# 32 product tiles with the batch on the partitions, summed along rows by ScalarE, GpSimd and VectorE

## The edit

Of the 124 tiles, 32 are computed the other way round. For such a tile TensorE loads 64x128 of `e_pair` (128 elements of the batch of one field) as weights and streams four pieces of `w` (512 columns) past them, so the batch lies on the partitions and eight partner fields of 64 numbers along the free side. A group of four such tiles, one for each quarter of the batch, stands in place of four tiles of before; there are eight groups, in blocks 9 and 11 to 15. VectorE multiplies them by the gathered rows of blocks 4 to 7 or 8 to 11, which are kept in `kept`. The sums over 64 numbers are then taken along the free side: 21 tiles by ScalarE with 16 activations each that have an accumulated output, 10 by GpSimd with six halving adds each, and one by a reduction of VectorE. The sums land in `z_rows_sb`, which TensorE turns with four transposes after the last tile into the fourth bank of `z`. ScalarE's row sums stand three tiles behind in its order, after the copies of that place. The 92 other tiles go as before; they use six slots of their own (`column_prod`), and the 32 use four (`row_prod`). The columns summed by TensorE now fill three banks, and the bursts come when eight of them are ready and four tiles have passed. The gathers of the last blocks no longer wait for a slot, since each block has rows of its own. The tiles of both kinds are mixed within a block as `block_tiles` says, and the transposes of blocks 7 to 15 stand 2 to 6 tiles ahead of the block.

```diff
@@ -32,29 +32,87 @@
     return [(side, 2 * k + side, (2 * j, 2 * j + 1)) for side in range(2)]
-TILES = [(k, j) for k in range(NK)
-         for j in list(range(k // 2 * 2)) + ["cross"] * (k % 2) + ["last"] * (k % 4 == 3)]
-UNITS = [tile_units(k, j) for k, j in TILES]
-FIRST = [sum(t[0] < k for t in TILES) for k in range(NK + 1)]
-FIRST_UNIT = [sum(map(len, UNITS[:m])) for m in range(len(TILES) + 1)]
-UNIT_AT = [(m, side) for m in range(len(TILES)) for side, _, _ in UNITS[m]]
-NT = len(TILES)
-NU = FIRST_UNIT[NT]
-CHUNKS = [0, 4] + list(range(8, NT, 8)) + [NT]
-CHUNK_OF = [max(n for n, first in enumerate(CHUNKS) if first <= m) for m in range(NT)]
-P_SLOTS = 8
-U_SLOTS = 3
-ROW_SLOTS = 11
 HOT_BLOCKS = 3
 HOT = 2 * HOT_BLOCKS
 HOT_ROWS = 1000
 HC = 8
-ID_SLOTS = [0, 1, 2, 8, 9, 10]
+PIECES = [(k, j) for k in range(NK)
+          for j in list(range(k // 2 * 2)) + ["cross"] * (k % 2) + ["last"] * (k % 4 == 3)]
+PIECE_AT = {piece: n for n, piece in enumerate(PIECES)}
+NW = len(PIECES)
+KEPT = [range(4, 8), range(8, 12)]
+KEPT_BLOCKS = [k for blocks in KEPT for k in blocks]
+KEPT_FIELDS = 8
+SUM_BY = {
+    (9, 0): ["act", "dve", "act", "act"],
+    (11, 0): ["act", "act", "act", "act"],
+    (12, 1): ["act", "act", "pool", "act"],
+    (13, 0): ["pool", "act", "act", "pool"],
+    (13, 1): ["pool", "act", "act", "pool"],
+    (14, 0): ["act", "pool", "act", "pool"],
+    (14, 1): ["act", "act", "pool", "act"],
+    (15, 1): ["act", "pool", "act", "pool"],
+}
+Z_AT = {group: 2 * KEPT_FIELDS * n for n, group in enumerate(SUM_BY)}
+PAD = {9: 3, 10: 1, 11: 2, 12: 2, 13: 2, 15: 5}
+def block_tiles(k):
+    sets = [n for b, n in SUM_BY if b == k]
+    columns = [j for j in range(k // 2 * 2) if not any(j in KEPT[n] for n in sets)]
+    columns += ["cross"] * (k % 2) + ["last"] * (k % 4 == 3)
+    in_rows = [("rows", n, t) for n in sets for t in range(BT)]
+    tiles = list(columns)
+    for n, tile in reversed(list(enumerate(in_rows))):
+        tiles.insert(n * len(columns) // (len(in_rows) + PAD.get(k, 0)), tile)
+    return tiles
+TILES = [(k, j) for k in range(NK) for j in block_tiles(k)]
+NT = len(TILES)
+FIRST = [sum(t[0] < k for t in TILES) for k in range(NK + 1)]
+IN_ROWS = [isinstance(j, tuple) for _, j in TILES]
+PLACE = [sum(IN_ROWS[i] == IN_ROWS[m] for i in range(m)) for m in range(NT)]
+OF_KIND = {kind: [m for m in range(NT) if IN_ROWS[m] == kind] for kind in (False, True)}
+ROWS_SUM = {m: SUM_BY[TILES[m][0], TILES[m][1][1]][TILES[m][1][2]] for m in range(NT) if IN_ROWS[m]}
+ROWS_COUNT = {m: sum(ROWS_SUM[i] == ROWS_SUM[m] for i in ROWS_SUM if i <= m) for m in ROWS_SUM}
+ROWS_LAST = {e: sum(x == e for x in ROWS_SUM.values()) for e in ("act", "dve", "pool")}
+UNITS = [[] if IN_ROWS[m] else tile_units(k, j) for m, (k, j) in enumerate(TILES)]
+FIRST_UNIT = [sum(map(len, UNITS[:m])) for m in range(NT + 1)]
+UNIT_AT = [(m, n) for m in range(NT) for n in range(len(UNITS[m]))]
+NU = FIRST_UNIT[NT]
+CHUNKS = [0, 4] + list(range(8, NW, 8)) + [NW]
+CHUNK_OF = [max(n for n, first in enumerate(CHUNKS) if first <= m) for m in range(NW)]
+C_SLOTS = 6
+R_SLOTS = 4
+U_SLOTS = 3
+OTHERS = [k for k in range(HOT_BLOCKS, NK) if k not in KEPT_BLOCKS]
+ID_KEPT, ID_OTHERS = KEPT[1], OTHERS[-2:]
 GROUPS, GROUP = 4, P // 4
 BANKS = 4
+COLUMN_BANKS = BANKS - 1
 BANK_UNITS = P // 2
-assert 2 * NU + DENSE == BANKS * P
+assert 2 * NU + DENSE == COLUMN_BANKS * P
+assert len(SUM_BY) * 2 * KEPT_FIELDS == P
 BURST, BEHIND = 4, 1
@@ -67,20 +125,21 @@
 def burst_stops():
-    stops, at = [], 0
+    stops, at, last = [], 0, -1
     for m in range(NT):
-        if m % BURST == BURST - 1:
-            stop = FIRST_UNIT[m - BEHIND] // GROUPS * GROUPS
+        stop = FIRST_UNIT[max(m - BEHIND, 0)] // GROUPS * GROUPS
+        if stop - at >= 2 * BURST and m - last >= BURST or m == BURST - 1:
             edge = (at // BANK_UNITS + 1) * BANK_UNITS
-            at = max(at, min(stop, edge))
+            at, last = min(stop, edge), m
         stops.append(at)
     return stops
 STOPS = burst_stops()
-BANK_FULL = [next(m for m in range(NT) if STOPS[m] >= BANK_UNITS * (q + 1)) for q in range(BANKS - 1)]
+BANK_FULL = [next(m for m in range(NT) if STOPS[m] >= BANK_UNITS * (q + 1)) for q in range(COLUMN_BANKS - 1)]
+BURSTS = [m for m in range(NT) if STOPS[m] > (STOPS[m - 1] if m else 0)]
+LATE = 3
 PE_AHEAD = [[] for _ in range(NT + 1)]
 PE_BETWEEN = [[] for _ in range(NT + 1)]
...
 PE_AHEAD[0] += [("look_up", 0), ("look_up", 1), ("look_up", 2)]
 DVE_AHEAD[0] += [("look_up", 0), ("look_up", 1), ("look_up", 2)]
 ACT_AHEAD[0] += [("whole", 0), ("whole", 1), ("mixed", 0), ("whole", 2)]
+TURNED_BEFORE = {7: 2, 8: 3, 9: 3, 10: 4, 11: 2, 12: 6, 13: 5, 14: 3, 15: 5}
 for _k in range(HOT_BLOCKS, NK):
-    _m = FIRST[_k] - 2 if _k in (7, 8) else FIRST[_k] // BURST * BURST - 1
+    _m = FIRST[_k] - TURNED_BEFORE[_k] if _k in TURNED_BEFORE else max([m for m in BURSTS if m < FIRST[_k]], default=-1)
     if _m < 0:
         PE_AHEAD[0].append(("transpose", _k))
     else:
@@ -103,6 +163,10 @@
 for _q, _m in enumerate(BANK_FULL):
     ACT_AHEAD[_m + 1].append(("bank", _q))
+for _m in ROWS_SUM:
+    if ROWS_SUM[_m] == "act":
+        ACT_AHEAD[min(_m + 1 + LATE, NT)].append(("rows", _m))
 def tower(nc, order, ids, hot_ids, hot, tables, kp, w1, b1, w2, b2, w3, dense_t, consts, dense_sel, out):
     f32, i32 = mybir.dt.float32, mybir.dt.int32
@@ -118,14 +182,17 @@
             return ctx.enter_context(nc.semaphore(name))
         idx = sb("idx", [P, BT, F], i32)
-        rows = sb("rows", [P, ROW_SLOTS, BT, 2, D])
+        rows = sb("rows", [P, len(OTHERS), BT, 2, D])
+        kept = sb("kept", [P, len(KEPT), BT, KEPT_FIELDS, D])
+        z_rows_sb = sb("z_rows_sb", [P, BT, P])
         consts_sb = sb("consts_sb", [P, P + 2 * GROUP + HC])
         dense_sel_sb = sb("dense_sel_sb", [DENSE, GROUPS, GROUP])
         dense_sb = sb("dense_sb", [DENSE, B])
         e_pair = sb("e_pair", [P, NK, B])
-        w = sb("w", [P, NT, P])
+        w = sb("w", [P, NW, P])
         mixed = sb("mixed", [P, 2, 2, B])
-        prod = sb("prod", [P, P_SLOTS, 2, B])
+        column_prod = sb("column_prod", [P, C_SLOTS, 2, B])
+        row_prod = sb("row_prod", [P, R_SLOTS, 2, B])
         z = sb("z", [P, BANKS, B])
         w1_sb = sb("w1_sb", [P, 4, H1])
         w2_sb = sb("w2_sb", [P, H1 // P, H2])
@@ -141,8 +208,9 @@
...
         u_done = sem("u_done")
         prod_done = sem("prod_done")
         summed = sem("summed")
+        rows_summed = {e: sem(f"rows_summed_{e}") for e in ROWS_LAST}
+        pool_added = sem("pool_added")
+        rows_turned = sem("rows_turned")
         bank_out = sem("bank_out")
         h1_acc = sem("h1_acc")
         h1_done = sem("h1_done")
@@ -180,6 +251,29 @@
         def whole_bank(k):
             return u_ps[:, 2, k, :] if k < 2 else t_ps[:]
+        def gathered_rows(k, t):
+            for n, blocks in enumerate(KEPT):
+                if k in blocks:
+                    return kept[:, n, t, 2 * (k - blocks.start):2 * (k - blocks.start) + 2, :]
+            return rows[:, OTHERS.index(k), t, :, :]
+        def product(m):
+            if IN_ROWS[m]:
+                return row_prod[:, PLACE[m] % R_SLOTS, :, :]
+            return column_prod[:, PLACE[m] % C_SLOTS, :, :]
+        def slot_free(engine, m):
+            at = PLACE[m] - (R_SLOTS if IN_ROWS[m] else C_SLOTS)
+            if at >= 0:
+                old = OF_KIND[IN_ROWS[m]][at]
+                if IN_ROWS[old]:
+                    engine.wait_ge(rows_summed[ROWS_SUM[old]], ROWS_COUNT[old])
+                else:
+                    engine.wait_ge(summed, -(-FIRST_UNIT[old + 1] // GROUPS))
         @block.sync
         def _(sp):
@@ -220,17 +314,31 @@
         def _(pool):
             pool.wait_ge(ids_in, 16)
             for k in range(HOT_BLOCKS, NK):
-                if k % ROW_SLOTS in ID_SLOTS and k < HOT_BLOCKS + ROW_SLOTS:
-                    pool.wait_ge(hot_one_done, 2 * HC * (ID_SLOTS.index(k % ROW_SLOTS) // 2 + 1))
-                if k >= HOT_BLOCKS + ROW_SLOTS:
-                    pool.wait_ge(turned, k - HOT_BLOCKS - ROW_SLOTS + 1)
+                if k == ID_KEPT.start or k in ID_OTHERS:
+                    pool.wait_ge(hot_one_done, 2 * HC * (2 if k in ID_KEPT else 3))
                 for c in (2 * k, 2 * k + 1):
                     for t in range(BT):
                         nc.gpsimd.indirect_dma_start(
-                            out=rows[:, k % ROW_SLOTS, t, c % 2, :], out_offset=None, in_=tables[order[c]],
+                            out=gathered_rows(k, t)[:, c % 2, :], out_offset=None, in_=tables[order[c]],
                             in_offset=bass.IndirectOffsetOnAxis(ap=idx[:, t, order[c]:order[c] + 1], axis=0),
                         ).then_inc(gathered[k], 16)
+            halves = 0
+            for m in ROWS_SUM:
+                if ROWS_SUM[m] == "pool":
+                    k, (_, n, t) = TILES[m]
```

(113 more changed lines are left out.)

## The computation

```python
e = jnp.stack([tbl_0[ids[:, 0]], ..., tbl_31[ids[:, 31]]], axis=1)   # 512 x 32 x 64
row, col = np.triu_indices(32, k=1)                                  # 496 pairs
z = jnp.einsum('bni,oni,bno->bn', e[:, row], L0_rec_kernel, e[:, col])
h = jnp.concatenate([z, dense_ctx], axis=1)                          # 512 x (496 + 16)
h = jnp.maximum(h @ W_top1 + b_top1, 0.0)                            # 512 wide
h = jnp.maximum(h @ W_top2 + b_top2, 0.0)                            # 256 wide
y = h @ W_top3
```

## Where the time went without the edit

| | |
|---|---|
| time, median of 3 runs | 238.63 us (238.43 to 238.98) |
| profiled execution: its time, and its span | 238.1 us, 236.3 us |
| granted TensorE clock, mean | 0.998 of full speed |
| TensorE busy | 223.6 us, 95% of the span |
| VectorE busy | 164.4 us, 70% |
| ScalarE busy | 35.8 us, 15% |
| GpSimd busy | 99.8 us, 42%, all before about 142 us |
| share of the chain that ended last | PE 81%, POOL 10%, DMA 4% |
| of it: products (L358), column sums (L378) | 45%, 24% |

### Profiler output for the unedited kernel

The page is one execution under the profiler, slowest core; times in us unless marked ns, Lnnn a source line. Parts: engine busy times, 40 slices in busy tenths (PEclk is TensorE's granted clock), DMA queues, the critical chain, the costliest instruction groups (busy, mean ns, idle before and its releaser), DMA issues.

```text
span 236.3 us, 3002 instructions
## 1 busy us (share of the span) xinstructions
PE 223.6 (95%) x1212; PEld 86.3 (37%) x1212; DVE 164.4 (70%) x181; ACT 35.8 (15%) x53; POOL 99.8 (42%) x108
## 2 busy tenths in 40 slices
PE   0799987999999999999999999999999999999995
PEld 0466532333333333333333333333332333333441
DVE  0899659487787887788788978787796777870000
ACT  2001350400310050000400002200000310000122
POOL 1777777777777777777777710000000000000000
PEclk9999999999999999999999999999999999999999
DMA  6999998111111111111111100000000000000000
GB/s 175 380 379 386 385 383 279 26 29 31 27 23 31 28 25 27 28 28 23 30 28 28 26 11 0 0 3 0 0 0 3 0 0 0 3 0 0 1 0 0
DMA packets 8933, 16.69 MB, mean 71 GB/s; under 512 B 2612, under 2 KB 3400, under 8 KB 8920
## 3 DMA queue, kind: packets, MB, share of 16 engines
q1 hardware_dynamic: 5304, 12.93, 15.2%
q0 software_dynamic: 3328, 3.41, 6.7%
q10 hardware_dynamic: 288, 0.17, 0.3%
HBM read 16.50 MB, written 0.00 MB: 70 GB/s over the span
## 4 chain that ended last, share of the span: by engine, by line
PE 81%; POOL 10%; DMA 4%; issue 3%; ACT 0%
PE u_ps L358 45%; PE z_ps L378 24%; POOL rows L230 10%; PE u_ps L386 6%; PE u_ps L420 3%; PE t_ps L343 3%; DMA rows<-in_tbl,idx 3%; DMA idx<-in_ids 2%; PE z_ps L375 0%; ACT h L280 0%; PE t_ps L428 0%; ACT y L283 0%
## 5 line engine op out<-in xcount | busy, mean ns | idle before, releaser
L320 DVE TENSOR_TENSOR prod<-u_ps,e_pair 128x1024 f32<-128x1024 f32 x112 | 129.9, 1217 | 33.0 <-PE u_ps L358 33.0
L358 PE MATMUL u_ps<-e_pair,w 64*128 64x512 f32 x496 | 115.4, 603 | 0.0
L230 POOL DMA_INDIRECT rows<-in_tbl,idx x104 | 99.6, 958 | 36.4 <-issue 31.4
L358 PEld LDWEIGHTS u_ps<-e_pair,w 64*128 64x128 f32 x496 | 44.9, 186 | 68.8 <-issue 42.9
L378 PE MATMUL z_ps<-prod,consts_sb 128*32 128x512 f32 x496 | 59.9, 599 | 0.0
L248 ACT COPY e_pair<-t_ps 128x512 f32<-128x512 f32 x14 | 8.2, 587 | 125.7 <-PE t_ps L343 121.8
L378 PEld LDWEIGHTS z_ps<-prod,consts_sb 128*32 128x32 f32 x496 | 12.8, 109 | 36.4 <-issue 18.4
L299 DVE TENSOR_SCALAR prod<-rows,consts_sb 128x512 f32<-128x512 int32 x48 | 20.5, 492 | 6.0 <-DMA consts_sb<-in_consts 6.0
L332 PE MATMUL u_ps<-prod,h 128*64 128x512 f32 x64 | 15.5, 635 | 7.5 <-DVE prod L299 7.5
L386 PE MATMUL u_ps<-z,w_sb 128*128 128x512 f32 x32 | 14.3, 599 | 0.0
L332 PEld LDWEIGHTS u_ps<-prod,h 128*64 128x64 f32 x64 | 9.2, 148 | 12.8 <-DMA h<-in_hot 7.4
(11 more groups left out here) (19 smaller groups left out, 20.2 us busy)
## 6 DMA issues: line engine op xcount, KB each, us to landing
w<-in_kp SPq DMA_DIRECT2D x14, 512.0 KB, 15.6
rows<-in_tbl,idx POOLq DMA_INDIRECT x104, 2.5
rows<-in_hot_ids SPq DMA_DIRECT2D x6, 256.0 KB, 5.9
h<-in_hot SPq DMA_DIRECT2D x3, 512.0 KB, 6.8
w_sb<-in_w SPq DMA_DIRECT2D x1, 1024.0 KB, 18.2
w<-in_kp SPq DMA_DIRECT2D x3, 256.0 KB, 9.7
w_sb<-in_w SPq DMA_DIRECT2D x1, 512.0 KB, 17.6
consts_sb<-in_consts ACTq DMA_DIRECT2D x1, 100.0 KB, 5.6
```

The lines of the kernel that those rows point to most:

```text
L230: nc.gpsimd.indirect_dma_start(out=rows[:, k % ROW_SLOTS, t, c % 2, :], out_offset=None, in_=tables[order[c]], in_offset=bass.IndirectOffs ...
L320: nc.vector.tensor_tensor(made, have, e_pair[:, j:j + 1, :].broadcast_to([P, 2, B]), ALU.mult).then_inc(prod_done, 1)
L358: last = nc.tensor.matmul(u_ps[:, m % U_SLOTS, side, :], w[own, m, :], e_pair[own, c // 2, :], start=True, stop=True)
```

## On the chip

The edit saved 3.6% of the run time.

The changed kernel takes 229.91 us (median, 229.56 to 230.84) against 238.53 us for the kernel before on the same chip: ratio 0.9644, 95% interval 0.9623 to 0.9665, or 8.6 us. 228.4 us was forecast, between 224.4 and 236.0.

A forecast was written before the change was run, and what follows sets the result against it. The prediction took TensorE to bound blocks 9 to 15, with its column sums on the path. From 238.63 us it took 14.2 us and added 4 us of allowances, giving 228.4 us, between 224.4 and 236.0.

The forecast's parts named there:

- forecast ceiling: Most the change could gain: 14.8 us of column sums leaving TensorE, less 0.6 us for four transposes, 14.2 us.
- That TensorE bounds the kernel, and the column sums lie on the path: Blocks 9 to 15: TensorE needs 5.48 us for four tiles, VectorE 4.62; 32 tiles' column sums are 14.8 us.
- That the tail only changes its order, with 0.6 us for four transposes: At the end: four transposes come in at 0.6 us, as for a block; the rest is only reordered.
- The allowance of 2 us for VectorE and TensorE waiting for each other: Blocks 13 and 14: both evenly loaded, about 15.1 against 14.7 us, then both about 16 us; 2 us lost.
- The allowance of 2 us for ScalarE: Blocks 12 to 15: row sums and copies take 64 to 82 us against TensorE's about 69; 2 us lost.
- That the two allowances add up to 4 us: Waits of VectorE and TensorE, 2 us, plus ScalarE at its limit, 2 us, taken off the gain.
- That GpSimd's ten tiles are few, with no price: GpSimd's row sums: no row prices an add there, and its ten tiles are few; no size given.
- The strongest way to a slower kernel: Blocks 12 to 15: ScalarE at 0.45 us an instruction needs 109 us, late sums delay copies; about 255 us, slower 0.10.
- ceiling kernel: Whole kernel with the full gain: 238.63 us less 14.2 us, with no allowance for waits; 224.4 us.

## Afterwards

### Why the prediction was right, and where its sizes missed

**The main cause of what was measured.** TensorE is freed of 15.4 us of column sums (59.9 us before, 44.5 us after), and because it bounded the kernel, nearly all of that is the gain that can be had. With VectorE's and ScalarE's added hindrance cut away (VectorE multiplying one of the two halves of each of the 32 tiles, ScalarE taking 4 of 16 row sums per tile), the kernel took 224.05 us, 14.3 us under the kernel before. The forecast ceiling was 14.2 us. The full kernel takes 229.91 us, because VectorE and ScalarE hold TensorE back in turn, for 5.9 us: 5.3 in blocks 13 to 15 and 0.6 ahead of them.

**That TensorE bounds the kernel, and the column sums lie on the path: right.** Ahead of block 13, where only 12 tiles were changed, the path became 6.0 us shorter; with both hindrances cut it was 6.6 us shorter.

**That the tail only changes its order, with 0.6 us for four transposes: nearly right.** The transposes took 0.44 us. TensorE waits 0.6 us for VectorE's last product ahead of the layers on top, where it did not wait before; the ceiling comes out all the same.

**The allowance of 2 us for VectorE and TensorE waiting for each other: right in kind, a little small.** The forecast compared 15.1 us of VectorE with 14.7 us of TensorE in block 13. The trace shows products there at 1.13 us each, VectorE's step, instead of TensorE's 0.86 us. With VectorE's share alone cut, the kernel took 227.17 us, 2.7 us less.

**The allowance of 2 us for ScalarE: close in size, by a partly wrong price and a wrong comparison.** The forecast put a tile of row sums at 4.0 to 5.3 us, from copies of other sizes, and found ScalarE at its limit over blocks 12 to 15. A tile measures 3.88 us (64 instructions for two tiles 7.76 us). Over the four blocks that is 54 us and some 8 us of copies, less than the forecast's 69 us of TensorE, so by this comparison nothing would have been lost. But the work is not spread evenly. Blocks 13 and 14 give ScalarE nine tiles, 35 us, and 4 us of copies, 39 us in all, where TensorE took 31.9 us with both hindrances cut, and only four slots lie between. That makes VectorE wait for a slot twice, 2.7 us, and TensorE stand idle 1.56 us. With ScalarE's sums alone cut to a quarter, the kernel took 227.72 us, 2.2 us less. With one tile's sums moved to GpSimd and nothing left out, it took 228.30 us, 1.6 us less. So that the allowance came within 0.2 us of the effect is luck in part.

**That the two allowances add up to 4 us: 1.9 us too small.** The single cuts give 2.7 and 2.2 us, both together 5.9 us. Where one hindrance is taken away, the other is met sooner: with VectorE's cut, VectorE's waits for ScalarE grew from 2.7 to 4.6 us, and the path runs over ScalarE for 26 us on end. How much this adds is less sure, 1.0 us by the medians and 0.6 us in the profiled stretch of blocks 13 to 15, and the noise of the times is as large. The 1.5 us between 228.4 and 229.91 us are these 1.9 us, less 0.1 us in the ceiling and some 0.3 us by which the kernel before itself differed between the times compared.

**That GpSimd's ten tiles are few, with no price: right in effect.** Its six adds took 3.6 us per tile, and no row shows an engine waiting for them.

**The strongest way to a slower kernel: it did not come, and the price in it was wrong.** It supposed 0.45 us for an activation with an accumulated output. The activation of 64 elements takes 0.243 us in its row, and the read of the accumulator that follows 0.189 us; together that is 0.43 us, but they overlap, and one sum starts 0.24 us behind the other. The 255 us of that way also stand without their working: 109 less 69 us is 40 us, on a ceiling kernel of 224.4 us. The Trainium skill, page "ScalarE: Activation LUTs", section "What ACT_TABLE_LOAD costs", gives 186 ns and 0.833 ns per element for an activation with immediate scale and bias, by which an estimate for 64 elements is 239 ns, and says that activations back to back overlap by some 93 ns. The row of 243 ns agrees, and here each row overlaps the next, be it the read or the activation, by about 0.1 us. The second half of that way, that late row sums would hold up the copies of new blocks, is real. In this kernel the order prevents it: the sums stand three tiles behind, after the copies. With the sums right behind their tile, the kernel took 238.43 us, the time of the kernel before. TensorE then waited 2.8 and 3.7 us for the copies of blocks 14 and 15, and ran near half its clock for 3.4 and 6.8 us after that.

**What stays open.** How far other slots would go (five or six for the changed tiles) was not tried, and so not how much of ScalarE's 2.2 us is lack of slots and how much is lack of speed. The change also made the bursts fewer and moved the transposes of new blocks and the gathers' slots; no run takes one of these back alone, so their share in the 14.3 us is not known.

### What to carry to other kernels

Work taken off the engine that bounds a kernel is worth its full time only as long as the next engines have room in every stretch; compare them block by block, with the number of slots between, since a mean over the stage hid here that ScalarE needed 39 us against 32 in two blocks. Where two engines both come near the one that bounds, cut each alone and both together, and see whether the gains add up; here they gave 2.7, 2.2 and 5.9 us, where 2 and 2 had been allowed. An engine that serves the bounding one with copies must have them ahead of its bulk work in its order; here that place alone was worth 8 us or more of 230.

### What the runs showed of the hardware that was not expected

- An accumulated output on ScalarE comes as an instruction of its own (189 ns in its row). The pair keeps a pace of 0.24 us for a sum of 64 elements, no more than the activation's row alone (0.243 us). What pace the activations would keep without the read, no run shows. ScalarE's busy time on the page, 116.5 us, is less than the 143.8 us of the two groups, since their rows overlap. Timeline of the kernel after (start us, us):

```profile
157.74 0.25 ACT L375 ACTIVATE row_prod<-row_prod 128x64 f32<-128x64 f32 x1
157.89 0.19 ACT L375 ACTIVATION_READ_ACCUMULATOR row_prod<-row_prod 128x1 f32 x1
157.98 0.25 ACT L375 ACTIVATE row_prod<-row_prod 128x64 f32<-128x64 f32 x1
```

- Six adds of GpSimd from 512 down to 16 elements take 3.6 us, less than the sums of the same tile on ScalarE. Its rows by size (us in total and mean ns behind the bar):

```profile
L335 POOL TENSOR_TENSOR row_prod<-row_prod 128x512 f32<-128x512 f32 x10 | 12.7, 1272 | 21.7 <-DVE row_prod L436 21.6
...
L335 POOL TENSOR_TENSOR row_prod<-row_prod 128x64 f32<-128x64 f32 x10 | 3.2, 322 | 0.8
...
L340 POOL TENSOR_TENSOR z_rows_sb<-row_prod 128x16 f32<-128x16 f32 x10 | 2.2, 216 | 0.8
```

- With the row sums right behind their tile, the granted clock read 0.58 for the 3.36 us behind a wait of TensorE of 2.81 us, so that the wait cost half as much again (1.4 us) in slower products. Behind a wait of 3.68 us it read 0.55 for 6.79 us, which cost 3.0 us. Behind the 1.56 us in which TensorE stands idle in the changed kernel, it read 1.00.
